# A two-layer fp32 network on one core: both ends of the second layer are rearranged

## The chip, the core and the metric

The kernel runs on one core of a Trainium2 chip. The metric is the device time of the program in microseconds (us), the median of several runs. Lower is better. The engines are called TensorE (PE in the profile), VectorE (DVE), ScalarE (ACT), GpSimd (POOL) and SyncE (SP), which here only issues DMAs.

## The reference

The input x is 16 images of 256 channels by 32 x 32 pixels, fp32. Two layers follow one another; everything is fp32.

```
# layer 0: attention over the 1024 pixels of an image
xn   = group_norm(x, 8 groups) * w + b
q, k, v = split(qkv_w @ xn + qkv_b)            # 4 heads of 64
a    = softmax(q^T k * 64**-0.5)
y    = x + p_w @ (a v) + p_b

# layer 1: depthwise 3x3, linear attention in 15x15 windows, linear MLP
x1   = y + conv3x3_depthwise(y) + conv_b
xw   = windows_15x15(zero_pad(x1))             # 32 -> 45: 9 windows, 5 of them cut
q, k, v = split(xw @ wqkv.T + bqkv)            # 8 heads of 32
q, k = softplus(q / |q|), softplus(k / |k|)
kv   = k^T v * 32**-0.5 ; ksum = sum(k) + 1e-6
o    = (q @ kv) / (q . ksum)
x2   = x1 + o
out  = x2 + (x2 @ fc1.T + bfc1) @ fc2.T + bfc2
```

The MLP has no nonlinearity, so the kernel folds it into one 256 x 256 matrix: M = I + fc1^T fc2^T, with a bias vector.

## The kernel before

`program` calls `layer0` and then `layer1`; between them y lies in HBM (`layer0_out`). Each is one block of five instruction streams, one for each engine, written out by hand: every wait is a `wait_ge` on a semaphore and every engine works strictly in the order of its stream. Images are the outer loop in both layers (`for_images`; first and last ones are written out, the others are a loop on the engines).

Precision: TensorE multiplies fp32r, a shortened fp32. Each operand is therefore split into an upper part (a cast to fp32r, tiles ending in `_u`) and a lower part (value minus upper part, `_l`), and a product is three matmuls: upper x upper, upper x lower, lower x upper.

*End of layer 0.* SyncE (L320 to L325) waits for the last additions of the projection into `yt`, stores `yt` as y[15] and then waits, at L325, until all stores have landed. After that the block ends and all engines meet at a barrier (L147).

*Start of layer 1.* SyncE issues, in this order, `vecs`, `tap`, image 0 into `y_in` (`load`, L1131 to L1135), fc1, fc2, wqkvT, the row of k and v biases (`kvb`), and two small bias rows, all counted on `w_in`. TensorE waits for all six and then computes the fold of fc1 and fc2 into three PSUM slots (`early`; L1179, L1183). ScalarE pads the image (`pad`, L1306), starts the convolution with the centre tap (`begin_conv`, L1314), one half of 128 channels at a time. VectorE adds eight taps (`convolve`, L1523) to the half in the PSUM tile `conv`; the last tap of half 0 writes `x1`, that of half 1 is `last_tap` (L1536) and writes window order. Between the two halves VectorE splits `kvb` and the weights (`kvb_u`, `kvb_rows`, `w_u`, `w_l`; L1631 to L1638; w lies in the storage of `q_f` meanwhile, fc1 in that of `x2`, fc2 in that of `res`). ScalarE brings half 0 into window order and casts x1 to `x1_u` (`upper_x1`, L1324 and L1329), GpSimd makes `x1_l` (`lower_x1`, L1761). VectorE then adds the identity to the fold in PSUM and splits it into `m_u` and `m_l` (L1644 to L1653). TensorE begins the products of image 0 after `w_ready` and both halves of `x1_l`.

*An image of layer 1* gives TensorE this order of work (`PRODUCTS1`): k and v for nine token tiles, q in two halves, then for the image before it the denominators `den`, the folded MLP `mlp` of the image before that, the numerators `num`, and the squares of q (`norm`) and the states (`state`) of its own. These go through three PSUM slots (`SLOTS1`) in turn. The other engines for q: ScalarE Ln of the norm (`q_ln_norm`, L1366), a clamp on GpSimd (`clamp_q`, L1745), Exp on ScalarE (`q_rnorm`, L1373), times q on GpSimd (`normalise_q`, L1751), Exp and Ln on ScalarE (`q_exp_`, `q_soft`, L1377, L1383). For the output: `log_den` and `reciprocal` on ScalarE, `weighted` on VectorE (L1624), `add_attention` on GpSimd (L1757), `upper_x2` on ScalarE (L1423), `lower_x2` on GpSimd (L1766), the folded MLP on TensorE, and `reorder` on ScalarE back to pixel order (L1432). The store follows on SyncE. VectorE also makes the masked tables from the states (`tables`, L1610, L1612).

*The end.* The last image's block has no next image beside it. After it stand the tails: TensorE runs `mlp` of image 14 (24 matmuls), `den` and `num` of image 15 (80 matmuls), `mlp` of image 15 (24). ScalarE first runs both `reorder` of image 14 and then q's Exp and Ln. The quoted lines are ScalarE's tail:

```
            for m in range(CT):
                reorder(tail1, B - 1, m)
            for t in range(CT):
                q_exp_(B - 1, t)
                q_soft(B - 1, t)
            for t in range(CT):
                log_den(tail1, B, t)
                reciprocal(tail1, B, t)
            for t in range(CT):
                upper_x2(B, t)
            for m in range(CT):
                reorder(tail2, B, m)
```

## Time and profile before

| what | value |
|---|---|
| median of 3 runs | 2691.74 us (2691.2 to 2693.57) |
| the profiled execution | 2689.83 us |
| its span | 2688.1 us, granted TensorE clock 0.981 on average |
| layer 0's last DMA issued | at 1862.49 us |
| TensorE's first product of image 0 in layer 1 | at 1906.04 us |
| a steady image of layer 1 | 45.50 us |
| last 89 us (from 2600) | TensorE busy 57.51 us, clock 0.83 |
| busy over the span: PE, DVE, ACT, POOL | 96%, 66%, 73%, 66% |

The span is the time from the first to the last instruction of the profiled execution; about 1.7 us lie around it. All times below count from the start of the span. The profile names a line of the kernel, an engine, an operation and its tiles (out<-in). A figure in brackets behind a row is the idle time of the engine just before it and what ended it.

### The profile page before, as it was taken

The page shows a single profiled execution, that of the slowest core. Times are in us where ns is not written, and L with a number is a line of the kernel's source. Part 1 is how long each engine was busy: PE and PEld are TensorE (multiplying, and loading weights), DVE is VectorE, ACT ScalarE, POOL GpSimd, SP SyncE. Part 2 cuts the span into 40 slices and gives each one's busy share as a digit, 9 for nine tenths or more (in the row PEclk, how much of TensorE's full clock was granted, in tenths as well). Part 3 has the DMA queues.
Part 4 walks back from the last instruction along what each step waited for, and adds up shares of the span by engine and source line. Part 5 has one row for each costly group of instructions (what it writes and reads, how often), then busy time and mean ns, then how long its engine had stood idle before and what let it go on. Part 6 is the DMA issues. An engine that isn't in the chain of part 4 may idle for free. (4 is left out here: it accounts for less than half of the span.)

```text
span 2688.1 us, 37294 instructions
## 1 busy us (share of the span) xinstructions
PE 2572.4 (96%) x12200; PEld 2093.6 (78%) x12200; DVE 1786.5 (66%) x2007; ACT 1960.1 (73%) x2152; POOL 1777.4 (66%) x780
## 2 busy tenths in 40 slices
PE   6999999999999999999999999995799999999995
PEld 5788887888878788787887878884578888888884
DVE  6665656656566665666656566652888888888861
ACT  4777767677776777767777677764478888888873
POOL 3768778687777877778787786866154546464633
PEclk9999999999999999999999999997799999999997
DMA  4333323332333323234232252332001010101000
GB/s 110 77 73 94 84 64 94 84 95 63 85 82 83 108 54 94 78 74 121 47 101 78 62 130 49 82 83 79 32 18 62 31 62 31 62 31 62 31 32 31
DMA packets 56146, 189.36 MB, mean 70 GB/s; under 512 B 8100, under 2 KB 10407, under 8 KB 56103
## 3 DMA queue, kind: packets, MB, share of 16 engines
q1 hardware_dynamic: 56102, 188.80, 25.8%
q8 instruction: 25, 0.41, 0.1%
q14 instruction: 19, 0.15, 0.0%
HBM read 54.55 MB, written 33.55 MB: 33 GB/s over the span
## 5 line engine op out<-in xcount | busy, mean ns | idle before, releaser
L901 POOL TENSOR_TENSOR p_l<-p_f,p_u 128x1024 fp32r<-128x1024 f32 x512 | 1224.2, 2405 | 359.9 <-ACT p_u L571 328.0
L566 ACT ACTIVATE p_f<-slot 128x1024 f32<-128x1024 f32 x512 | 524.4, 1024 | 369.4 <-PE slot L411 364.9
L695 DVE TENSOR_REDUCE neg_max<-slot 128x1 f32<-128x1024 f32 x512 | 608.6, 1221 | 254.1 <-PE slot L383 250.4
L571 ACT CAST p_u<-p_f 128x1024 fp32r<-128x1024 f32 x512 | 538.5, 1052 | 16.2
L425 PE MATMUL av<-p_u,v_on 128*128 128x512 f32 x1024 | 329.4, 403 | 7.4 <-ACT rec L579 3.9
L430 PE MATMUL av<-p_l,v_on 128*128 128x512 f32 x1024 | 322.2, 396 | 3.5 <-POOL p_l L901 3.5
L409 PE MATMUL slot<-qry,key 128*128 128x512 f32 x1024 | 323.8, 397 | 1.4 <-DVE qry L703 1.4
L427 PE MATMUL av<-p_u,v_lo 128*128 128x512 f32 x1024 | 323.4, 397 | 0.0
L411 PE MATMUL slot<-qry,key 128*128 128x512 f32 x1024 | 320.5, 394 | 0.0
L1523 DVE SCALAR_TENSOR_TENSOR conv<-y_pad,tap,conv 128x1024 f32<-128x1024 f32 x224 | 288.2, 1287 | 39.5 <-ACT conv L1314 31.0
L383 PE MATMUL slot<-key,qry 128*128 128x512 f32 x1024 | 288.7, 394 | 4.1 <-DVE v_lo L687 3.1
L430 PEld LDWEIGHTS av<-p_l,v_on 128*128 128x128 f32 x1024 | 192.3, 188 | 51.8 <-POOL p_l L901 4.5
L383 PEld LDWEIGHTS slot<-key,qry 128*128 128x128 f32 x1024 | 193.3, 189 | 50.0 <-DVE v_lo L687 3.5
L425 PEld LDWEIGHTS av<-p_u,v_on 128*128 128x128 f32 x1024 | 185.7, 188 | 58.7 <-issue 16.8
L411 PEld LDWEIGHTS slot<-qry,key 128*128 128x128 f32 x1024 | 193.0, 188 | 46.3
L427 PEld LDWEIGHTS av<-p_u,v_lo 128*128 128x128 f32 x1024 | 192.9, 188 | 45.3
L409 PEld LDWEIGHTS slot<-qry,key 128*128 128x128 f32 x1024 | 190.4, 188 | 48.3 <-DVE qk_l L677 2.2
L677 DVE SCALAR_TENSOR_TENSOR qk_l<-slot,vecs,qk_u 128x1024 fp32r<-128x1024 f32 x64 | 82.2, 1284 | 113.3 <-ACT qk_u L544 113.1
L731 DVE SCALAR_TENSOR_TENSOR yt<-slot,out_bias,yt 128x1024 f32<-128x1024 f32 x32 | 41.1, 1284 | 173.9 <-PE slot L335 173.9
L906 POOL TENSOR_TENSOR o_l<-o_n,o_u 128x1024 fp32r<-128x1024 f32 x31 | 74.5, 2404 | 113.2 <-DVE o_u L717 113.2
L1757 POOL TENSOR_TENSOR x<-x1wb,x 128x1024 f32<-128x1024 f32 x16 | 37.8, 2361 | 165.2 <-DVE x L1624 165.2
L1757 POOL TENSOR_TENSOR x<-x1wa,x 128x1024 f32<-128x1024 f32 x16 | 37.8, 2362 | 163.2 <-DVE x L1624 163.2
(190 smaller groups left out, 4938.5 us busy)
## 6 DMA issues: line engine op xcount, KB each, us to landing
qry<-qk_u SPq DMA_DIRECT2D x128, 256.0 KB, 4.8
key<-qk_u SPq DMA_DIRECT2D x128, 256.0 KB, 4.4
key<-qk_l SPq DMA_DIRECT2D x64, 256.0 KB, 5.1
qry<-qk_l SPq DMA_DIRECT2D x64, 256.0 KB, 4.6
yt<-in_x SPq DMA_DIRECT2D x16, 1024.0 KB, 5.2
layer_out<-yt SPq DMA_DIRECT2D x16, 1024.0 KB, 4.1
y_in<-layer_out SPq DMA_DIRECT2D x16, 1024.0 KB, 4.9
out<-res SPq DMA_DIRECT2D x16, 1024.0 KB, 4.0
```

Source lines behind the costliest of these rows:

```text
L383: mm = nc.tensor.matmul(out[:, n], qry1[:, h % HEADS0, i * P:(i + 1) * P], key1[:, h % HEADS0, n], start=True, stop=True)
L409: nc.tensor.matmul(out[:, n], key1[:, h, jj], qry1[:, h, n], start=True, stop=False)
L411: mm = nc.tensor.matmul(out[:, n], key2[:, s, jj], qry2[:, s, n], start=False, stop=True)
L425: nc.tensor.matmul(av[:, n], upper, p_u[:, r, n], start=(j == 0), stop=False)
L427: nc.tensor.matmul(av[:, n], lower, p_u[:, r, n], start=False, stop=False)
L430: mm = nc.tensor.matmul(av[:, n], upper, p_l[:, r, n], start=False, stop=(j == JT - 1))
L566: nc.scalar.activation(p_f[:, g % WHOLE_RING, :], src[:], ACT.Exp, scale=SCALE).then_inc(it.free, 1)
L571: nc.scalar.copy(p_u[:, g % RING, :], p_f[:, g % WHOLE_RING, :]).then_inc(p_u_ready, 1)
L677: nc.vector.scalar_tensor_tensor(out=qk_l[:, what, :], in0=src[:], scalar=qkv_bias[:, CT * what + pair:CT * what + pair + 1], in1=qk_u[:, ...
L695: nc.vector.tensor_reduce(neg_max[:, i:i + 1], src[:], AX.X, ALU.max, negate=True).then_inc(it.free, 1)
L901: nc.gpsimd.tensor_tensor(p_l[:, g % RING, :], p_f[:, g % WHOLE_RING, :], p_u[:, g % RING, :].bitcast(F32), ALU.subtract).then_inc(p_l_rea ...
L1523: nc.vector.scalar_tensor_tensor(out=image_view(to), in0=y_pad[:, t, dy:dy + SIDE, dx:dx + SIDE], scalar=tap[:, t, 3 * dy + dx:3 * dy + dx ...
```

## The change

What it does, part by part:

- **The seam.** `yt` and the semaphore `y_out` are now made in `program` and outlive `layer0`. SyncE no longer waits for the last store at the end of layer 0; the wait for all stores of y stands in layer 1 ahead of the load of image 1.
- **Loads.** wqkvT is loaded ahead of fc1 and fc2, and each group has a semaphore of its own (`w_in`, `fc_in`, `rows_in`). TensorE's fold waits for fc1 and fc2 alone.
- **Weights.** `w_u` is cast on ScalarE between the two `begin_conv`, `w_l` is made on GpSimd after the constants that v needs. The bias splits on VectorE move behind the last tap.
- **Fold.** ScalarE copies the fold out of PSUM into new SBUF tiles `fold` and `fold_b` ahead of the second half of `x1_u`; VectorE adds the identity and splits it there. TensorE waits for the copies ahead of its first product, for the bias splits (`bias_split`) ahead of `kv 1` of image 0, and for the split fold (`fold_split`) ahead of image 1.
- **Last image.** `clamp_q` and `lower_x2` run on VectorE, and after it `add_attention` and `lower_x2` too. ScalarE's q functions go ahead of the two `reorder` of image 14. The last store is split into two halves of 512 KB.

The diff, cut:

```diff
@@ layer0, sync @@
             sp.dma_start(channel_tiles(y[B - 1]), yt[:]).then_inc(y_out, DMA)
-            sp.wait_ge(y_out, DMA * B)
@@ layer1, sync @@
-            for dst, src in ((fc1_f, channel_tiles(fc1)), (fc2_f, channel_tiles(fc2T)), (w_f, channel_tiles(wqkvT)),
-                             (kvb[:], kv_bias.unsqueeze(0).broadcast_to([P, 2 * C]))):
-                sp.dma_start(dst, src).then_inc(w_in, DMA)
+            sp.dma_start(w_f, channel_tiles(wqkvT)).then_inc(w_in, DMA)
+            sp.dma_start(fc1_f, channel_tiles(fc1)).then_inc(fc_in, DMA)
+            sp.dma_start(fc2_f, channel_tiles(fc2T)).then_inc(fc_in, DMA)
+            sp.dma_start(kvb[:], kv_bias.unsqueeze(0).broadcast_to([P, 2 * C])).then_inc(rows_in, DMA)
...
+            sp.wait_ge(y_out, DMA * B)
             load(1)
...
             store(B - 2)
-            store(B - 1)
-            sp.wait_ge(out_sent, DMA * B)
+            for m in range(CT):
+                sp.wait_ge(out_ready, ORDERS * (CT * (B - 1) + m + 1))
+                sp.dma_start(channel_tiles(out[B - 1])[:, m, :], res[:, m, :]).then_inc(out_sent, DMA)
+            sp.wait_ge(out_sent, DMA * (B + 1))
@@ tensor @@
-            pe.wait_ge(w_in, 6 * DMA)
+            pe.wait_ge(fc_in, 2 * DMA)
...
-            pe.wait_ge(w_ready, 1)
+            pe.wait_ge(fold_out, 3)
+            pe.wait_ge(w_split, 2)
             pe.wait_ge(consts, 1)
...
+                    if first and (what, i) == ("kv", 1):
+                        pe.wait_ge(bias_split, 3)
+                    if early and not first and (what, i) == ("kv", 0):
+                        pe.wait_ge(fold_split, 7)
@@ scalar @@
-            for t in range(CT):
-                begin_conv(0, t)
-            for t in range(CT):
-                upper_x1(0, 0, None, t)
+            begin_conv(0, 0)
+            act.wait_ge(w_in, DMA)
+            nc.scalar.copy(w_u[:], w_f).then_inc(w_split, 1)
+            begin_conv(0, 1)
+            upper_x1(0, 0, None, 0)
+            act.wait_ge(mlp_made, 1)
+            for m in range(CT):
+                nc.scalar.copy(fold[:, m, :], early[m][:, 0:C]).then_inc(fold_out, 1)
+            nc.scalar.copy(fold_b[:], early[2][:, 0:CT]).then_inc(fold_out, 1)
+            upper_x1(0, 0, None, 1)
...
-            for m in range(CT):
-                reorder(tail1, B - 1, m)
-            for t in range(CT):
-                q_exp_(B - 1, t)
-                q_soft(B - 1, t)
+            q_exp_(B - 1, 0)
+            q_soft(B - 1, 0)
+            q_exp_(B - 1, 1)
+            q_soft(B - 1, 1)
+            reorder(tail1, B - 1, 0)
+            reorder(tail1, B - 1, 1)
@@ vector, image @@
+                if last:
+                    clamp_q(b, 0)
                 tables(sl, b, 0)
+                if last:
+                    clamp_q(b, 1)
                 tables(sl, b, 1)
                 tables(sl, b, 2)
+                if last:
+                    lower_x2(b, 0)
+                    lower_x2(b, 1)
...
             for t in range(CT):
                 weighted(tail1, B, t)
+                add_attention(tail1, (B - 1) % 2, t)
+            for t in range(CT):
+                lower_x2(B, t)
@@ gpsimd @@
+            pool.wait_ge(w_split, 1)
+            nc.gpsimd.tensor_tensor(w_l[:], w_f, w_u[:].bitcast(F32), ALU.subtract).then_inc(w_split, 1)
...
-                clamp_q(b, 0)
-                clamp_q(b, 1)
+                if not last:
+                    clamp_q(b, 0)
+                    clamp_q(b, 1)
                 normalise_q(b, 0)
                 normalise_q(b, 1)
-                if not first:
+                if not first and not last:
                     lower_x2(b, 0)
                     lower_x2(b, 1)
             for_images(pool, image)
-            for t in range(CT):
-                add_attention(tail1, (B - 1) % 2, t)
-            for t in range(CT):
-                lower_x2(B, t)
```

How the instructions stand on the engines. Names as in the section on the kernel; `x` is `x1` or `x2`, `q_f` in front of image 0 holds wqkvT. The line numbers of the change are its own.

VectorE at the start of layer 1, before, from the last tap of half 0 on:

```order
L1523 SCALAR_TENSOR_TENSOR x<-y_pad,tap,conv 128x1024 [waits l1_tapped0]
L1631 CAST kvb_u<-kvb 128x512 [waits l1_w_in]
L1632 CAST kvb_rows<-kvb 64x512
L1633 CAST w_u<-q_f 128x1536
L1636 TENSOR_TENSOR kvb_rows<-kvb,kvb_u 64x512 [waits l1_bias_split,l1_w_split]
L1638 TENSOR_TENSOR w_l<-q_f,w_u 128x1536
L1523 SCALAR_TENSOR_TENSOR conv<-y_pad,tap,conv 128x1024 [waits l1_centred]
```

The same engine and place with the change; the second fence begins behind the last tap of half 1:

```order
L1541 SCALAR_TENSOR_TENSOR x<-y_pad,tap,conv 128x1024 [waits l1_tapped0]
L1541 SCALAR_TENSOR_TENSOR conv<-y_pad,tap,conv 128x1024 [waits l1_centred]
L1541 SCALAR_TENSOR_TENSOR conv<-y_pad,tap,conv 128x1024 [waits l1_tapped1] x6
L1554 SCALAR_TENSOR_TENSOR x1wa<-y_pad,tap,conv 128x225 [waits l1_tapped1]
```

```order
L1667 CAST kvb_u<-kvb 128x512 [waits l1_rows_in]
L1668 CAST kvb_rows<-kvb 64x512
L1670 TENSOR_TENSOR kvb_rows<-kvb,kvb_u 64x512 [waits l1_bias_split]
L1675 TENSOR_TENSOR fold<-fold,ident 128x128 [waits l1_consts,l1_fold_out]
L1675 TENSOR_TENSOR fold<-fold,ident 128x128
L1679 CAST m_u<-fold 128x256 [waits l1_fold_split]
L1679 CAST m_u<-fold 128x256
L1682 TENSOR_TENSOR m_l<-fold,m_u 128x256 [waits l1_fold_split]
```

The five splits between the halves are gone; three of them stand behind the last tap, ahead of the fold, whose operands now lie in SBUF, and the two of the weights are on ScalarE and GpSimd.

VectorE from the tables of the last image to the end, before:

```order
L1610 TENSOR_TENSOR kv<-slot_0,head_scale 128x768 [waits l1_kv_ready,slot1_full0]
L1612 SCALAR_TENSOR_TENSOR ks<-slot_0,head_ones 128x384 x2
L1624 TENSOR_TENSOR x<-slot_2,x 128x1024 [waits l1_kv_ready,slot1_full2,l1_rec_ready]
L1624 TENSOR_TENSOR x<-slot_0,x 128x1024 [waits slot1_full0,l1_rec_ready]
L1042 UNCONDITIONAL_BRANCH
```

The same with the change:

```order
L1640 TENSOR_SCALAR q_w<-q_w 128x1024 [waits l1_q_ln]
L1628 TENSOR_TENSOR kv<-slot_0,head_scale 128x768 [waits slot1_full0]
L1630 SCALAR_TENSOR_TENSOR ks<-slot_0,head_ones 128x384 x2
L1640 TENSOR_SCALAR q_w<-q_w 128x1024 [waits l1_kv_ready,l1_q_ln]
...
L1645 TENSOR_TENSOR x_l<-x,x_u 128x1024 [waits l1_kv_ready,l1_x2_u_ready]
L1645 TENSOR_TENSOR x_l<-x,x_u 128x1024 [waits l1_x2_u_ready]
L1658 TENSOR_TENSOR x<-slot_2,x 128x1024 [waits slot1_full2,l1_rec_ready]
L1651 TENSOR_TENSOR x<-x1wb,x 128x1024 [waits slot1_free2]
L1658 TENSOR_TENSOR x<-slot_0,x 128x1024 [waits slot1_full0,l1_rec_ready]
L1651 TENSOR_TENSOR x<-x1wb,x 128x1024 [waits slot1_free0]
L1645 TENSOR_TENSOR x_l<-x,x_u 128x1024 [waits l1_x2_u_ready] x2
```

VectorE has taken over the two clamps, both pairs of lower halves and the two additions; on GpSimd only `normalise_q` is left of them in the last image.

## Rows read from the trace of the kernel before

**Rows 1.** Windows of one steady image: window, length, then busy us of PE, PEld, DVE, ACT, POOL, clock, DMA, GB/s.

```profile
2062.00:2107.50 45.50, 45.39 (x248) 37.67 (x247) 40.10 (x54) 38.83 (x53) 24.40 (x10) 1.00 0.14 50
```

**Rows 2.** Timeline of SyncE at the seam: start, us, engine, line, operation.

```profile
1862.49 0.39 SPq L324 DMA_DIRECT2D layer_out<-yt  x1
1866.95 0.36 SPq L1137 DMA_DIRECT2D vecs<-in_vectors  x1
1867.84 0.46 SPq L1135 DMA_DIRECT2D y_in<-layer_out  x1
```

**Rows 3.** Waits of SyncE at the seam: line, releaser, us in total, times, longest.

```profile
SPq L147 <- DMA layer_out<-yt: 3.6, 1, 3.6
```

**Rows 4.** DMA in 40 slices from 1861 to 1882 us, tenths busy.

```profile
DMA  0000499995000139399999999999999999999800
```

**Rows 5.** Timeline of ScalarE at the start of layer 1.

```profile
1873.17 2.00 ACT L1306 COPY y_pad<-y_in 128x1024 f32<-128x1024 f32 x2 [4.94 <-DMA y_in<-layer_out]
...
1887.04 1.21 ACT L1314 ACTIVATE conv<-y_in,vecs,centre 128x1024 f32<-128x1024 f32 x1 [10.63 <-DVE x L1523]
...
1902.42 1.04 ACT L1329 CAST x_u<-x1wa 128x1024 fp32r<-128x1024 f32 x1 [11.71 <-DVE x1wa L1536]
```

**Rows 6.** Timeline of VectorE at the start of layer 1.

```profile
1869.09 2.08 DVE L1627 TENSOR_SCALAR centre<-tap 128x2 f32<-128x2 f32 x1 [6.68 <-DMA tap<-in_taps]
...
1886.92 0.42 DVE L1631 CAST kvb_u<-kvb 128x512 fp32r<-128x512 f32 x1
...
1888.57 0.69 DVE L1636 TENSOR_TENSOR kvb_rows<-kvb,kvb_u 64x512 fp32r<-64x512 f32 x1
...
1890.96 9.23 DVE L1523 SCALAR_TENSOR_TENSOR conv<-y_pad,tap,conv 128x1024 f32<-128x1024 f32 x7
1900.23 2.15 DVE L1536 SCALAR_TENSOR_TENSOR x1wa<-y_pad,tap,conv 128x225 f32<-128x225 f32 x8
```

**Rows 7.** Timeline of TensorE at the start of layer 1.

```profile
1881.79 9.91 PE L1179 MATMUL slot<-res,x 128*128 128x256 f32 x32 [20.71 <-DMA v<-in_kv_bias]
...
1906.04 0.74 PE L1171 MATMUL slot<-w_u,x_u 128*113 128x512 f32 x1 [10.14 <-POOL x_l L1761]
```

**Rows 8.** Chain that ended last, from 2600 us: start, us, what.

```profile
2605.83 5.70 PE slot L1171 x24
...
2626.82 2.76 POOL q_w L1745
2629.59 4.63 POOL q_w L1751 x2
2634.22 4.60 POOL x_l L1766 x2
...
2638.86 7.17 PE slot L1171 x24
...
2652.19 12.77 PE slot L1259 x80
...
2665.05 1.24 DVE x L1624
...
2673.35 8.56 PE slot L1171 x24
```

**Rows 9.** Source view of L778: duration in ns, minimum/median/maximum.

```profile
L778 DVE TENSOR_TENSOR newton<-rstd x16: 160/2365/2406, 11.2 to 1660.0; 128x2 f32<-128x2 f32 x16
```

**Rows 10.** Source views of L717 and L887: a cast and a subtraction on VectorE.

```profile
L717 DVE CAST o_u<-o_n x32: 678/689/696, 115.1 to 1854.3; 128x1024 fp32r<-128x1024 f32 x32
...
L887 DVE TENSOR_TENSOR o_l<-o_n,o_u x1: 1226/1226/1226, 1855.0 to 1855.0; 128x1024 fp32r<-128x1024 f32 x1
```

**Rows 11.** Timeline of ScalarE in the last image.

```profile
2626.75 1.15 ACT L1373 ACTIVATE q_w<-q_w,unlift 128x1024 f32<-128x1024 f32 x1
```

**Rows 12.** Timeline of VectorE in the last image.

```profile
2630.44 1.01 DVE L1612 SCALAR_TENSOR_TENSOR ks<-slot,head_ones 128x384 f32<-128x384 f32 x2
```

**Rows 13.** Timeline of TensorE: the 80 products of the tail.

```profile
2652.19 7.24 PE L1259 MATMUL slot<-q_s,ks 128*128 128x225 f32 x40 [6.17 <-ACT q_s L1383]
2659.28 5.66 PE L1259 MATMUL slot<-q_s,kv 128*128 128x225 f32 x40
```

More of the change, by code:

```diff
@@ L1019, with layer1 @@
 TAIL2 = [("mlp", 0), ("mlp", 1)]
-def layer1(nc, y, vectors, taps, wqkvT, kv_bias, fc1, fc2T, out):
+def layer1(nc, y, vectors, taps, wqkvT, kv_bias, fc1, fc2T, out, y_out):
     B, C, N = y.shape
@@ L1786, in _ @@
             for_images(pool, image)
-            for t in range(CT):
-                add_attention(tail1, (B - 1) % 2, t)
-            for t in range(CT):
-                lower_x2(B, t)
 def program(nc, x, vectors0, qkv_wT, p_wT, vectors1, taps, wqkvT, kv_bias, fc1, fc2T, out):
     y = nc.dram_tensor("layer0_out", x.shape, F32).ap()
-    layer0(nc, x, vectors0, qkv_wT, p_wT, y)
-    layer1(nc, y, vectors1, taps, wqkvT, kv_bias, fc1, fc2T, out)
+    B, C, N = x.shape
+    with ExitStack() as ctx:
+        yt = ctx.enter_context(nc.sbuf_tensor("yt", [P, C // P, N], F32))
+        y_out = ctx.enter_context(nc.semaphore("y_out"))
+        layer0(nc, x, vectors0, qkv_wT, p_wT, y, yt, y_out)
+        layer1(nc, y, vectors1, taps, wqkvT, kv_bias, fc1, fc2T, out, y_out)
 def kernel(**inputs):
```

66 lines of the change are left out of this document (38 added, 28 removed).

## The prediction, as put on record before the changed kernel had run

> **What bounds the kernel now.** I read the windows first, then the seam between the two layers engine by engine, then the chain of waits over the last 90 us. A steady image of layer 1 takes 45.50 us, of which TensorE is busy 45.39 at full clock [rows 1]. The change touches no instruction of these images, and an engine that is full in them cannot be helped from its side, so the reader should look only at the two ends: the 43 us between layer 0's last store and layer 1's first product, and the last 60 us, where TensorE has waits again.
>
> At the seam, SyncE issues the store of y[15] at 1862.49 and all engines begin layer 1 at 1866.95, when it has landed [rows 2, 3]. The load of image 0, issued at 1867.84, is in when ScalarE starts at 1873.17; of these 5.3 us only the last 3 move data [rows 4]. Then one chain runs: ScalarE pads and begins the convolution (1873.17), VectorE makes 8 taps, 4.0 us of splits of weights and bias (1886.92 to 1890.96), 7 taps and the last tap (to 1902.38), ScalarE rounds x1, GpSimd makes its lower half, and TensorE starts at 1906.04, with 10.14 us of idle time before it put down to that lower half [rows 5 to 7]. The fold of the MLP weights on TensorE ended before this idle time began, so it is not in the chain.
>
> At the end, the chain of waits shows GpSimd normalising q (from 2629.59) and making x2's lower halves (2634.22 to 2638.82), 24 products, a wait until q's table functions have run behind the reordering of image 14 (2652.19), 80 products, then 8.39 us from 2664.96 to the last 24 products at 2673.35 [rows 8].
>
> **The change part by part**, against the profiled execution's own 2689.83 us (span 2688.1; 1.9 us below the median 2691.74 of the runs shown, so the same gain is taken off the median at the end).
>
> 1. *No wait for the last store.* The issue ends at 1862.88 and the wait for the landing, 3.6 us [rows 3], goes. Layer 1 starts about 3.6 us sooner and its first load is issued at about 1864.2. What is late next is the queue: the 1 MB store moves data until slice 9 of the DMA row ends, at 1861 + 10 x 0.525 = 1866.2. The load began to move data 2.0 us after its issue (slice 17, 1869.9) [rows 4], now at 1866.2, just behind the store. I take **3.5 us**. The lower end is 1.4: if the load begins only after the store has landed at 1866.5, it moves data 2.0 us later at the latest, at 1868.5 and not 1869.9. VectorE's `centre`, 2.08 us at 1869.09 [rows 6], ends before the load's arrival at 1869.6 also if it has to wait for one of GpSimd's memsets again, so it is hidden.
>
> 2. *Splits off VectorE's way.* The 4.0 us between the taps of the two halves go [rows 6]. Their cover goes with them: `begin_conv` of the second half, 1.21 us from 1887.04 [rows 5], stood beside the splits and now stands bare; VectorE resumes at 1887.04 + 1.21 + 0.04 = 1888.29 and not at 1890.96. Gain **2.7 us**. The moved work: w_u's cast, 1.6 us (1.5 times the 1.04 of 1024 columns), and three fold copies, about 1.0 us, fit into ScalarE's waits of 10.63 and 11.71 us [rows 5]. w_l, 1.5 x 2.3 = 3.5 us by GpSimd's rate for 1024 columns [rows 8], is done by about 1879, 20 us before its use. In the DMA queue w goes ahead of fc1 and fc2; these no longer wait for the two bias rows, so the fold starts some 3 us sooner and ends about 3 us ahead of the last tap. Were it later, ScalarE's copies would hold x1_u, and TensorE with it: a slack, not a term.
>
> 3. *Bias splits and fold behind the last tap.* They now run on VectorE at the moment at which GpSimd wants to make x1's lower half. The subtraction for kvb_rows starts about 0.75 us after the last tap (two casts at a pitch of 0.33 and a signal) and takes 0.69 [rows 6]; GpSimd becomes ready 1.16 us after it (1900.23 + 2.15 = 1902.38; ScalarE's cast from 1902.42 takes 1.04, and a signal 0.08). If the two cannot run at once it starts 0.3 us late. That they cannot, row L778 shows: an instruction of 128x2 elements with SBUF inputs takes 0.16 us alone and 2.365 at the median, about one GpSimd subtraction [rows 9]. **-0.3 us**; ends of the range 0 and -2.5 (below). The seam gives 3.5 + 2.7 - 0.3 = **5.9 us**, and images 0 to 14 start as much sooner.
>
> 4. *The clamps of the last image on VectorE.* A cast of this size takes 0.69 us [rows 10]; GpSimd needs 2.76 [rows 8]. The first may meet GpSimd's last addition and wait for its end; the delay falls into VectorE's next wait for TensorE. The second begins when ScalarE's Ln ends, at 2626.6, and is done before its result is asked for. So GpSimd can multiply q as soon as ScalarE's first exponential ends, 2626.75 + 1.15 = 2627.90 [rows 11], and not at 2629.59: the pair of 4.63 [rows 8] ends at 2632.6.
>
> 5. *x2's lower halves on VectorE.* Its tables end at 2630.44 + 1.01 = 2631.45 [rows 12]. Two subtractions of 1.23 [rows 10] would end at 2634.05, were VectorE free to start. It isn't, if what L778 shows [rows 9] holds here: GpSimd's second multiplication holds it until 2632.6, and they end at 2635.05. TensorE then starts at 2635.1 and not 2638.86: **3.7 us**. The Trainium skill's page "SBUF — State Buffer", section "Who interferes with whom", states this as a rule: a VectorE instruction with two SBUF inputs and a GpSimd instruction that reads SBUF exclude each other for a whole instruction. By that rule the term is 3.7, without it 4.8.
>
> 6. *q's table functions ahead of the reordering.* ScalarE has them done at about 2635.2, long before the products end. The 80 products now follow the 24 at once: the idle 2652.19 - 2646.03 = 6.2 us goes. The first 40 of the 80 took 7.24 us after that idle time, the other 40 took 5.66 [rows 13]; without the idle time both take 5.66: 1.6 us. Each slot that they need is freed at least 1 us before. **7.8 us**.
>
> 7. *Last addition and lower halves on VectorE.* After the last of the 80: the product with the reciprocal, 1.24 [rows 8], the addition and two lower halves at 1.23 each, and 0.2 of signals: 5.1 instead of 8.39. **3.3 us**. The same work crosses engines twice less, and GpSimd is idle, so nothing excludes anything here.
>
> 8. *Last store in two halves.* The data of a 1 MB store fill slices 4 to 9 of the DMA row, the outer two by half: 2.6 us [rows 4]. The first half goes under the last reordering; of the second, half the data time is left: **1.3 us**.
>
> 9. *The two runs of 24 products* took 7.17 and 8.56 us, against 5.70 in the steady flow [rows 8]: after idle time the engine is granted 1.2 GHz for a while. They still come after idle time: ahead of the first it is 3.7 us shorter than before, ahead of the last 5.1 us and not 8.4; 6.2 were enough to slow the first 40 of the 80 [rows 13]. I take the durations as they are, 0 us; down to -4.3 in total if neither is slowed, up to +3 if both are slow throughout more of it.
>
> Sum: 5.9 + 3.7 + 7.8 + 3.3 + 1.3 = **22.0 us**, 2689.8 - 22.0 = 2667.8, and against the median 2691.7 - 22.0 = **2669.7 us**.
>
> **The rivals.**
> - *The last products are not slowed.* For: the idle time ahead of them is 5.1 us, and the shortest that has a slow start behind it in the rows is 6.2 [rows 13]. Against: that is near. Gain 8.56 - 5.70 = 2.9 more: 2666.8.
> - *VectorE keeps GpSimd out at the seam.* If, when the kvb_rows subtraction ends, VectorE goes on with the fold's additions, casts and subtractions, GpSimd waits for all of them, some 2.2 us more: 2671.9. For: they stand ready. Against: GpSimd has been waiting and should come first; then VectorE's fold is late, which its idle time in image 0 covers.
> - *The load waits for the store's landing:* 2.1 us back, 2671.8. Against: the loads that follow image 0's fill the DMA row without a gap [rows 4], so one does not hold the next.
> - *The seam still waits.* If the end of a layer's block holds for an outstanding DMA whatever the program says, the change doesn't do there what it says: 3.5 back, 2673.2. Against: SyncE's stream has a wait of its own for it there, at L325, which explains the 3.6 us [rows 3] alone.
> - *Slower than before.* The steady images grow. VectorE's large instructions with two SBUF inputs (L1590, L1564) now run while GpSimd rests; a start of image 1 in another phase between the two could put one of them behind a GpSimd instruction in every image. The price is up to one GpSimd instruction, 2.3 us [rows 8], in each of 15 images, and it decides from 22.0 / 15 = 1.5 us an image on: 2691.7, up to 2669.7 + 15 x 2.3 = 2704. Against: TensorE fills the image [rows 1] and VectorE is idle 5.4 us in it, so a shift is absorbed.
>
> **How the numbers follow.** Chances: the sum as worked out, within 2 us, 0.60; fast last products 0.12; the seam's port 0.10; the load behind the landing 0.10; the seam still waits 0.03; slower 0.015; the rest, misses of several small terms, 0.035. The range 2664.8 to 2674.6 takes in 2666.8 and 2 us of small terms below it, and above it the port and the load together (2674.0). About 0.2% (5.4 us) is what a measurement of this kernel can tell from no change; only the slower rival and a gain lost at both ends reach it: faster 0.97, same 0.015, slower 0.015.
>
> **What would show it.** At the seam: layer 1's first instruction about 0.5 us after the store's issue ends, `y_pad` at about 1869.7, VectorE's taps 1.3 us apart between the halves, and TensorE's first product near 1900.1. In steady images 45.5 us, unchanged. At the end: GpSimd's last instruction is the second multiplication of q, VectorE's lower halves start with its end, no idle time between 24 and 80 products, 5.1 us ahead of the last 24. Wrong would be: a steady image other than 45.5, a wait for fold copies ahead of x1_u, or ScalarE late with q's tables.

## The result and the profile after

The changed kernel takes 2669.34 us in the median (2667.43 to 2671.26, 4 runs) against 2691.47 us (2690.1 to 2693.57, 4 runs) for the kernel before on the same chip: ratio 0.9917 [0.9906, 0.9929], 22.1 us less. The profiled execution has a span of 2669.5 us against 2688.1.

Layer 0 is no help in comparing two executions. None of its instructions ahead of its last store changed, yet that store is issued at 1862.49 us in the profile before and at 1864.68 after, at 1863.42 in a second profile of the changed kernel (`again` below), and over all kernels below anywhere from 1861.5 to 1865.25. So I count from that issue (+ in what follows). From there to the end it is 825.6 us before and 804.8 after: **20.8 us** are the change's in these two executions.

| stretch | before | after | gained | forecast |
|---|---|---|---|---|
| store's issue to `y_pad` | 10.68 | 8.03 | 2.65 | 3.5 |
| `y_pad` to TensorE's first product | 32.87 | 30.29 | 2.58 | 2.4 |
| first product to ScalarE's squares of image 0's k (L1402) | 16.60 | 15.96 | 0.64 | 0 |
| image 0 to 1, same point | 40.37 | 40.35 | 0.0 | 0 |
| image 1 to 2 | 44.27 | 46.05 | **-1.78** | 0 |
| the 13 images behind it | 590.8 | 590.92 | -0.1 | 0 |
| from image 15's k squares to the end | 90.02 | 73.22 | 16.80 | 16.1 |

A steady image is as long as before [rows 1], and TensorE as full (one row of the windows; columns as there):

```profile
2212.35:2257.85 45.50, 45.40 (x249) 37.74 (x249) 39.86 (x52) 38.53 (x53) 24.54 (x11) 1.00 0.13 46
```

**The seam.** SyncE's timeline, to compare with [rows 2]:

```profile
1864.68 0.40 SPq L323 DMA_DIRECT2D layer_out<-yt  x1
...
1865.89 1.25 SPq L1139 DMA_DIRECT2D tap<-in_taps  x1
1867.19 0.56 SPq L1136 DMA_DIRECT2D y_in<-layer_out  x1
```

Layer 1 starts +0.81 us behind the issue, not +4.46: the whole wait of 3.65 us is gone. But issuing `tap` takes 1.25 us where it took 0.42, so `y_in` is issued at +2.51 and not at +1.7. The next rows, to compare with [rows 6], show VectorE's gap between the two halves, and then VectorE and GpSimd behind the last tap:

```profile
1885.26 1.28 DVE L1541 SCALAR_TENSOR_TENSOR x<-y_pad,tap,conv 128x1024 f32<-128x1024 f32 x1
1886.58 1.21 ACT L1324 ACTIVATE conv<-y_in,vecs,centre 128x1024 f32<-128x1024 f32 x1 [9.23 <-DVE x L1541]
1887.82 2.61 DVE L1541 SCALAR_TENSOR_TENSOR conv<-y_pad,tap,conv 128x1024 f32<-128x1024 f32 x2 [1.28 <-ACT conv L1324]
...
1899.94 0.69 DVE L1670 TENSOR_TENSOR kvb_rows<-kvb,kvb_u 64x512 fp32r<-64x512 f32 x1
...
1900.40 2.45 POOL L1802 TENSOR_TENSOR x_l<-x1wa,x_u 128x1024 fp32r<-128x1024 f32 x1 [7.74 <-ACT x_u L1339]
1900.66 2.54 DVE L1675 TENSOR_TENSOR fold<-fold,ident 128x128 f32<-128x128 f32 x2
```

The gap is the 1.28 us forecast. GpSimd's lower half begins while VectorE subtracts and takes 2.45 us instead of 2.35, so it is held 0.1 us. Then it is VectorE that stands: two additions that take 0.49 us when nothing is in their way (`low_dve` below) take 2.54 and end at 1903.20, just behind GpSimd's instruction (1902.85). Two instructions of VectorE were ready, and the waiting GpSimd came first.

**The tail.** VectorE's clamps and lower halves, GpSimd's last instructions, and TensorE's starts of 24, 80 and 24 products, to compare with [rows 8, 13] (from the timelines of three engines):

```profile
2620.92 1.31 DVE L1640 TENSOR_SCALAR q_w<-q_w 128x1024 f32<-128x1024 f32 x1 [1.68 <-ACT q_w L1376]
2624.87 0.69 DVE L1640 TENSOR_SCALAR q_w<-q_w 128x1024 f32<-128x1024 f32 x1 [0.85 <-ACT q_w L1376]
2629.82 3.27 DVE L1645 TENSOR_TENSOR x_l<-x,x_u 128x1024 fp32r<-128x1024 f32 x2 [0.15 <-DVE ks L1630]
...
2626.18 4.69 POOL L1792 TENSOR_TENSOR q_w<-q_f,q_w 128x1024 f32<-128x1024 f32 x2 [4.50 <-ACT q_w L1383]
...
2633.15 0.79 PE L1176 MATMUL slot<-x_u,m_u 128*128 128x512 f32 x1 [5.89 <-DVE x_l L1645]
2640.72 5.58 PE L1265 MATMUL slot<-q_s,ks 128*128 128x225 f32 x40
2646.16 5.67 PE L1265 MATMUL slot<-q_s,kv 128*128 128x225 f32 x40
2656.81 0.79 PE L1176 MATMUL slot<-x_u,m_u 128*128 128x512 f32 x1 [4.98 <-DVE x_l L1645]
```

And the end of the chain of waits (start, us, what):

```profile
2640.88 10.96 PE slot L1265 x80
...
2651.93 1.24 DVE x L1658
...
2653.19 1.22 DVE x L1651
2654.41 2.35 DVE x_l L1645 x2
...
2656.81 7.86 PE slot L1176 x24
```

The first clamp takes 1.31 us beside GpSimd's last addition, the second 0.69, and the pair of lower halves 3.27 instead of 2.46: the first of them takes 2.14 us and the second 1.21, and the pair ends 2.22 us behind GpSimd's second multiplication (2630.87), as two subtractions do that could not start before it. TensorE has no idle time between the 24 and the 80 products.

### The profile page after: what moved, and what is told of

Read it like the earlier page. It is cut to its first block and busy times, and to the rows that moved or that the text cites. A ratio compares the mean times of both kernels' runs of the same rounds, so it can differ in the third digit from the quotient of the medians.

```text
span 2669.5 us, 37296 instructions
## 1 busy us (share of the span) xinstructions
PE 2573.8 (96%) x12200; PEld 2094.6 (78%) x12200; DVE 1794.1 (67%) x2013; ACT 1962.5 (74%) x2156; POOL 1762.7 (66%) x773
```

## The experiments

In the tables `y_pad`, `y_in` and "first product" count from the last store's issue, "image 1" is the distance from ScalarE's squares of k in image 1 to those in image 2, and "tail" runs from those in image 15 to the end of the span. Ratios are to the kernel before in runs on the same chip. The first four ran together.

**The changed kernel once more, and its parts apart.** `again` is the changed kernel. `seam_only` is the kernel before with this alone:

```
-            sp.wait_ge(y_out, DMA * B)          # end of layer0
...
+            sp.wait_ge(y_out, DMA * B)          # layer1, ahead of load(1)
             load(1)
```

`head_only` is the changed kernel with the tail of before (clamps, lower halves, last addition, ScalarE's order, store). `tail_only` is the kernel before with that tail changed.

> The changed kernel once more, with more rounds, as the base for the other runs. Theory: between the execution profiled before and the one profiled after, layer 1 is 20.7 us shorter from the issue of the last y store on, 2.2 us of layer 0 are drift between executions (the store went out at 1862.49 and at 1864.68 us), and 1.8 us were lost in image 1, where TensorE's clock fell in one profile and not in the other. If so, here the seam (store issue to TensorE's first product) takes 38.3 us within 0.3, the tail (from the 24 products in the last image to the end of the span) 65.5 within 1, and the two other stretches may differ by 2 us from either profile; the median is 20 to 24 us below the kernel before. Rival: the 1.9 us lost between image 0 and the last image belong to the changed kernel; then image 1 to 2 takes 46.05 us again, not 44.3.

> The kernel before with the wait for the last y store taken out and nothing else (the wait stands ahead of the load of image 1). Theory: the block starts 0.81 us after the store's issue instead of 4.46, but SyncE needs longer for the issue of tap (1.25 instead of 0.42 us) while the store's data move, so image 0 arrives 2.65 us sooner and TensorE's first product comes 2.65 us sooner, 40.9 us after the store's issue instead of 43.55. Rival, the prediction's 3.5 us: the long issue of tap was chance, the first product comes 40.1 us after the store's issue. Median 2 to 4 us below the kernel before.

> The changed kernel with its last image and tails put back as before: only the start of layer 1 is changed. Theory: the parts add up, so the seam takes 38.3 us (5.2 less than before) and the tail is that of the kernel before, 82.3 us from the last image's 24 products to the end of the span; the median is 4 to 6 us below before. Rival: the start shifts the phase of the images against each other and loses part of it again by the end; then the stretch from the first product to the last image's 24 products is over 699.8 us by as much.

> The kernel before with the last image and the tails of the changed one. Theory: the seam takes 43.55 us as before, the tail 65.5 us within 1 instead of 82.3; median 16 to 18 us below before, and with the head alone it adds up to the whole. Rival: the tail gains only together with the head; then less than 15.

| kernel | median us | ratio | `y_pad` | first product | image 1 | tail |
|---|---|---|---|---|---|---|
| again | 2670.11 | 0.9905 [0.989, 0.9921] | +8.73 | +39.00 | 46.02 | 73.48 |
| seam_only | 2694.18 | 1.0 [0.9987, 1.0013] | +8.27 | +41.14 | 44.27 | 100.11 |
| head_only | 2687.05 | 0.9979 [0.9964, 0.9993] | +8.12 | +38.40 | 46.01 | 90.78 |
| tail_only | 2672.68 | 0.9923 [0.9909, 0.9936] | +10.72 | +43.59 | 44.26 | 72.64 |

The tail alone gives 17.4 us in its profile (90.02 to 72.64) and almost all of the gain in time: 19.8 us between the medians, more than the 16 to 18 expected. The seam without its wait starts TensorE 2.4 us sooner, and head_only 5.15 us; the splits and the fold are worth 2.6 of the difference (`y_pad` to first product 32.87 us in seam_only, 30.28 in head_only). But head_only also carries the loss in image 1, and seam_only doesn't. `again` has that loss too (46.02), so it is the changed kernel's, as its rival said. `again` misses its 38.3 within 0.3: its load is issued at +2.52 like the other's, and its pads start 0.7 us later. In the nine profiles of kernels that issue this load at +2.5, the pads start between +8.03 and +8.73, in six of them by +8.12.

The miss is seam_only's time: 2.4 us sooner at the seam, and no faster. Its eleven times lie in two groups, five from 2688.1 to 2690.2 and six from 2694.2 to 2699.7, four of these above 2699. The profiled execution is of the upper group, and shows what lengthened it (TensorE's timeline, columns as in [rows 13]):

```profile
2653.41 10.87 PE L1258 MATMUL slot<-q_s,ks 128*128 128x225 f32 x40 [6.17 <-ACT q_s L1382]
2664.14 10.85 PE L1258 MATMUL slot<-q_s,kv 128*128 128x225 f32 x40
...
2660.00:2670.00 10.00, 10.00 (x39) 9.59 (x39) 0.26 (x1) 3.14 (x3) 0.00 (x0) 0.50 0.01 2
```

The last row is a window, with the granted clock at 0.50. Behind the same idle time of 6.17 us as in [rows 13], all 80 products ran at 1.2 GHz and took 21.6 us instead of 12.8. The 24 products ahead took 8.6 us instead of 7.2; with the 8.8 us more for the 80 that makes up the 10.1 us by which this tail is longer than the one before, to 0.1 us. The kernel before has the same tail, and three of its 17 times beside these four kernels lie above 2695 us, as does one of head_only's seven. So in this execution, and by their times presumably in those, the idle time that the change takes away cost more than its own length: no time of the changed kernel is more than 2 us above its median. Why the clock stayed low in one execution and not in the other was not found.

**The tail's pieces undone, one at a time.**

```
 # undo_q: ScalarE
-            q_exp_(B - 1, 0) ... q_soft(B - 1, 1); reorder(tail1, B - 1, 0); reorder(tail1, B - 1, 1)
+            reorder(tail1, B - 1, 0); reorder(tail1, B - 1, 1); q_exp_(B - 1, 0) ... q_soft(B - 1, 1)
 # undo_lower: VectorE and GpSimd
-                if last: lower_x2(b, 0); lower_x2(b, 1)       # VectorE
-                if not first and not last:                    # GpSimd
+                if not first:
 # norm_dve: q's second half by VectorE
+                if last (behind lower_x2): q_w[:, 1, :] = q_f[:, 1, :] * q_w[:, 1, :]   # VectorE
-                normalise_q(b, 1)                             # GpSimd, last image
```

> The changed kernel with ScalarE's last functions in the order of before: both reorderings behind the 24 products first, then q_exp and q_soft of both halves. Everything else as in the changed kernel. Theory (the order is worth the idle and the clock): TensorE stands about 6.2 us ahead of the 80 products again, and these run partly at the lower clock, so from the start of the first 24 products to the end of the 80 it takes about 26.1 us as before instead of 18.7, and the time is 7.4 us more than with the changed kernel (ratio to the kernel before 0.994 instead of 0.991). Rival A (the gain came from the clamps and lower halves on VectorE, which are still there): 0 to 2 us more. Rival B (the idle also decides at which clock the 80 products run, as a profile of the kernel with the seam alone has shown, 21.7 us for them instead of 12.8): 7 us more in some executions and up to 16 more in others, so its times lie in two clusters some 10 us apart.

> The changed kernel with the two lower halves of image 14's x2 back on GpSimd, behind its two multiplications of q. The clamps stay on VectorE. Theory (prediction, item 5): GpSimd's multiplications end at 2630.87 in the changed kernel's profile and two subtractions of 2.32 us follow, so TensorE's 24 products start 2.35 us later than now (31.5 us behind the start of the 24 products before them instead of 29.2), and the time is 2.4 us more, the rest of the 3.9 us gained there being the clamps'. Rival (the shorter wait of the 80 products hides it, since q is ready before the 24 products end either way): it can't, TensorE takes the 24 products first in both; so a figure under 1.5 us would speak against the chain as read.

> The changed kernel with the multiplication of q's second half in the last image moved from GpSimd to VectorE, behind the two lower halves. It takes GpSimd off the port while VectorE subtracts. Theory (the two lower halves took 3.27 instead of 2.46 us because GpSimd's second multiplication held the port until 2630.87): VectorE's pair takes 2.4 to 2.5 us, TensorE's 24 products start 0.8 us earlier (28.4 us behind the 24 products before them instead of 29.2), and the 80 products still find q ready; the time is 0.8 us less. Rival A (the pair is as long without GpSimd, so the 0.8 us is something else's): no difference. Rival B (q's second half now comes late, since VectorE multiplies 1.23 us behind its subtractions and ScalarE needs 2.1 us more): TensorE idles ahead of the 80 products; by the rows q_s is ready 4 us before the 24 products end, so this would need more than 4 us.

| kernel | median us | ratio | 24 to 24 products | those to the last 24 | tail |
|---|---|---|---|---|---|
| changed (its profile) | 2669.34 | 0.9917 | 29.25 | 23.66 | 73.22 |
| undo_q | 2676.37 | 0.9946 [0.9933, 0.996] | 29.24 | 31.89 | 80.71 |
| undo_lower | 2672.79 | 0.9923 [0.991, 0.9937] | 31.63 | 23.95 | 76.02 |
| norm_dve | 2668.69 | 0.9911 [0.9898, 0.9925] | 28.33 | 23.91 | 72.66 |

undo_q loses 7.2 to 7.5 us of tail against the two profiles of the changed kernel (73.22 and 73.48): the forecast 7.4. It has the idle time of 6.17 us ahead of the 80 products again; they take 13.1 us. None of its five times lies 10 us off (2676.1 to 2680.2), so rival B's second group was not seen; five are too few to exclude it. The order of ScalarE's functions is worth 7.2 to 7.5, and rival A falls. undo_lower starts the 24 products 2.38 us later, against 2.35 expected, and its tail is 2.5 to 2.8 us longer. norm_dve shows the exclusion by taking GpSimd away (VectorE and GpSimd, and TensorE's start):

```profile
2623.64 2.37 POOL L1795 TENSOR_TENSOR q_w<-q_f,q_w 128x1024 f32<-128x1024 f32 x1 [4.50 <-ACT q_w L1383]
2627.28 2.36 DVE L1645 TENSOR_TENSOR x_l<-x,x_u 128x1024 fp32r<-128x1024 f32 x2 [0.15 <-DVE ks L1630]
2629.55 1.22 DVE L1727 TENSOR_TENSOR q_w<-q_f,q_w 128x1024 f32<-128x1024 f32 x1
...
2629.69 0.79 PE L1176 MATMUL slot<-x_u,m_u 128*128 128x512 f32 x1 [4.97 <-DVE x_l L1645]
```

The same pair on the same tiles takes 2.36 us with GpSimd at rest and 3.27 beside it, and TensorE starts 0.92 us sooner. Some 0.25 us is lost again before the last 24 products. In time it is 0.7 us below the changed kernel's median, too little to tell.

**The seam's pieces.**

```
 # seam_wait: end of layer0, on the changed kernel
+            sp.wait_ge(y_out, DMA * B)
 # y_first, in words: SyncE issues load(0) ahead of vecs and tap; ScalarE waits for the vectors behind pad(0, 0), pad(0, 1)
 # low_dve: VectorE, behind its two bias casts; GpSimd keeps lower_x1(0, 0, 0) only
+            dve.wait_ge(x1_u_ready, CT)
+            nc.vector.tensor_tensor(x1_l[:, 1, :], x1w[0][:, 1, :], x1_u[:, 1, :].bitcast(F32),
+                                    ALU.subtract).then_inc(x1_l_ready, 1)
```

> The changed kernel with one line back: the first layer waits for its last store (y_out) before it ends. Splits, fold and tail as in the changed kernel. Theory (the wait and the splits are worth 2.65 and 2.6 us on their own, and the fall of the clock in image 1 depends on when its idle comes, not on what is there): the pads start +10.7 us after the last store's issue instead of +8.1 to +8.7, TensorE's first product at +41.0 instead of +38.4, and the time is 2.65 us more than the changed kernel's if image 1 again takes 46.0 us, 0.8 us more if image 1 is back at 44.3 us. Rival (the later splits and fold themselves cost the 1.8 us in image 1): image 1 takes 46.0 us here too. Rival (the load waits for the store's landing either way): pads at +8.7 and no difference.

> The changed kernel with the load of the first image issued ahead of vecs and tap, and ScalarE's wait for the vectors behind the two pads. Issue of y_in at +0.81 us behind the last store's issue instead of +2.51. Theory A (the load starts when it is issued, some 5.5 us from issue to landing): the pads start at +6.4 instead of +8.0 to +8.7, TensorE's first product 1.7 us earlier. Theory B (the load's packets stand behind the store's, whose last ones leave at about +3.9 in the changed kernel, and the load's first at +4.7): 0.8 us earlier. Theory C (tap and vecs now stand behind 1 MB on the queues and come last, behind the pads): the first multiplication by the centre tap starts later than now by up to 1 us although the pads are earlier. The time: 0.8 us less by B.

> The changed kernel with the lower half of the first image's second channel half (x1_l of half 1, 2.45 us on GpSimd, which ends TensorE's last wait at the seam) taken by VectorE, right behind its two copies of the bias and ahead of its subtraction. Theory: VectorE starts it when ScalarE's upper half is there, about 1900.35 in the changed kernel's profile, and takes 1.23 us as its other subtractions of this size, so TensorE's first product comes 1.25 us earlier (store's issue to first product 37.1 to 37.7 us instead of 38.3 to 39.0), and the time falls by 1.2 us unless image 1's clock changes. Rival (it is held by the port as the two lower halves of the tail were, 3.27 for two, or by the first half's GpSimd subtraction): gain 0.4 us or less.

| kernel | median us | ratio | `y_in` issued | `y_pad` | first product | image 1 | tail |
|---|---|---|---|---|---|---|---|
| changed (its profile) | 2669.34 | 0.9917 | +2.51 | +8.03 | +38.32 | 46.05 | 73.22 |
| seam_wait | 2672.94 | 0.9931 [0.9917, 0.9944] | +5.31 | +10.88 | +41.17 | 46.02 | 73.48 |
| y_first | 2670.22 | 0.9919 [0.9906, 0.9933] | +0.82 | +7.88 | +38.24 | 46.01 | 73.25 |
| low_dve | 2665.74 | 0.9905 [0.989, 0.992] | +2.53 | +8.04 | +37.06 | 44.27 | 72.43 |

The wait for the store is worth 2.85 us of profile. With it back image 1 still takes 46.02 us, so the loss there comes with the new splits and not with the earlier start (seam_only has the start alone, and 44.27). Issuing the load 1.7 us sooner brings the pads from +8.03 to +7.88, 0.15 us, which is within what the nine profiles differ by; theory A falls, and most of B's 0.8 with it. C's delay is not seen: from `y_pad` to the first product it is 30.36 us against 30.29. Two sets of windows lay the same three stretches, from +2.4 us on, side by side (the last two figures are the DMA engines' busy share and GB/s), y_first first, then the changed kernel:

```profile
1864.80:1865.60 0.80, 0.00 (x0) 0.00 (x0) 0.00 (x0) 0.00 (x0) 0.65 (x2) 0.50 1.09 297
1865.60:1866.40 0.80, 0.00 (x0) 0.00 (x0) 0.00 (x0) 0.00 (x0) 0.80 (x1) 0.50 0.97 189
1866.40:1867.20 0.80, 0.00 (x0) 0.00 (x0) 0.00 (x0) 0.00 (x0) 0.80 (x1) 0.50 0.87 261
```

```profile
1867.08:1867.88 0.80, 0.00 (x0) 0.00 (x0) 0.00 (x0) 0.00 (x0) 0.65 (x2) 0.50 0.99 374
1867.88:1868.68 0.80, 0.00 (x0) 0.00 (x0) 0.00 (x0) 0.00 (x0) 0.80 (x1) 0.50 1.44 266
1868.68:1869.48 0.80, 0.00 (x0) 0.00 (x0) 0.22 (x1) 0.00 (x0) 0.80 (x1) 0.50 0.65 128
```

The two move about the same there, 0.60 and 0.61 MB, and the engines are busy from 0.65 up: the earlier issue adds no bytes. The Trainium skill's page "DMA: Bandwidth & Descriptors" says in the section "Queues, rings and completion order" that each DMA engine takes the descriptors of a queue in the order of its ring. By that a load issued at once still starts behind the store's last rows on each engine; the equal sums agree with it, though the windows don't say whose bytes they are.

The packets in the profile's DMA view say more. In order: y_first from its store's issue to +4.8 us, with the store's time to landing; the changed kernel from +3.74 to +4.02, and from a wider view its store's time to landing; the kernel before from +5.3 to +6.4 and from there to +7.2.

```profile
DMA packets 310, 1.20 MB, mean 251 GB/s; under 512 B 16, under 2 KB 16, under 8 KB 310
layer_out<-yt SPq DMA_DIRECT2D x1, 1024.0 KB, 5.0
...
DMA packets 217, 0.07 MB, mean 244 GB/s; under 512 B 202, under 2 KB 202, under 8 KB 217
layer_out<-yt SPq DMA_DIRECT2D x1, 1024.0 KB, 4.2
...
DMA packets 416, 0.02 MB, mean 15 GB/s; under 512 B 416, under 2 KB 416, under 8 KB 416
...
DMA packets 17, 0.07 MB, mean 87 GB/s; under 512 B 0, under 2 KB 0, under 8 KB 17
```

The store is 256 packets of 4 KB, and so is the load; the rows of `tap` and `vecs` are under 512 B. In y_first 294 large packets have begun by +4.8, so the load moves data before the store has landed at +5.0. It is not held by the small rows either, which stand behind it there (432 small packets from +6.4 to +7.8, 16 before). In the changed kernel the load's first 15 packets go between +3.74 and +4.02, just behind the last of the store's. In the kernel before they go from +6.4 on.

low_dve does what it should: TensorE's first product comes 1.26 us sooner than in the changed kernel.

```profile
1897.18 1.23 DVE L1670 TENSOR_TENSOR x_l<-x1wa,x_u 128x1024 fp32r<-128x1024 f32 x1 [0.44 <-ACT x_u L1339]
...
1898.56 0.74 PE L1176 MATMUL slot<-w_u,x_u 128*113 128x512 f32 x1 [6.87 <-DVE x_l L1670]
...
1899.16 0.49 DVE L1678 TENSOR_TENSOR fold<-fold,ident 128x128 f32<-128x128 f32 x2
```

And it does more: image 1 is back at 44.27 us, and the time is 4.4 us below `again`'s and 4.5 below y_first's, which ran beside it; from the last store's issue to the end of the span low_dve takes 801.1 us and the changed kernel 804.8.

**What image 1 loses.** In every kernel so far with the new splits but low_dve, VectorE stands 0.54 us ahead of `v_cut` in image 1 (0.15 in the three with the old splits), TensorE idles some 1.3 us a little later, and then the granted clock falls (changed kernel: VectorE's and TensorE's timelines, the profile's DMA view of 1971 to 1972 us, and a window with the granted clock at 0.72):

```profile
1971.15 1.51 DVE L1582 TENSOR_TENSOR v_cut<-v,cut_mask 128x1300 f32<-128x1300 f32 x1 [0.54 <-DVEq L1611]
...
1976.45 1.95 PE L1232 MATMUL slot<-q_w,head_ones 128*128 128x512 f32 x4 [1.28 <-DVE x L1658]
1981.42 1.96 PE L1232 MATMUL slot<-q_w,head_ones 128*128 128x512 f32 x4 [0.78 <-DVE x L1658]
...
q14 instruction: 1, 0.01, 3.0%
...
1987.00:1991.00 4.00, 3.03 (x16) 2.94 (x17) 3.04 (x6) 3.74 (x5) 3.87 (x2) 0.72 0.00 0
```

In that microsecond a transfer of instructions is on the queues. It starts at 1971.80, though, 0.65 us after `v_cut` has begun, and 0.65 to 0.94 us after it in the other seven profiles with this gap: it marks the place, and is not itself what VectorE waited for. low_dve has one VectorE instruction more, no such transfer there, no gap above 0.15 us and no fall. To part the instruction from the work, `one_more` adds an instruction that does nothing:

```
+            nc.vector.memset(spare[:], 0.0)
             nc.vector.tensor_scalar(centre[:], tap[:, :, 4], 1.0, None, ALU.add)...
```

> The changed kernel with one tiny instruction more on VectorE (a memset of a column that nothing reads, while VectorE waits for tap), so that VectorE's stream is as long ahead of image 0 as in low_dve; all other work, and the hold of the fold behind GpSimd's lower half, stay. What it tests: every kernel with the new head lost 0.54 us on VectorE ahead of v_cut in image 1, where a transfer of the queue q14 instruction stood in the same microsecond; TensorE then idled 1.28 instead of 0.88 us behind it, and the clock fell in image 1 (46.0 instead of 44.3 us); low_dve had neither. Theory (a load of VectorE's instructions falls on this place, and one instruction moves it): VectorE's gap ahead of v_cut is 0.15 us or less, TensorE's idle 0.9 us, image 1 takes 44.3 us, and the time is 1.8 us less than the changed kernel's with the first product no earlier (+38.3 to +39.0). Rival (the shorter VectorE work at the seam mended it in low_dve): image 1 takes 46.0 us and the time is the changed kernel's.

It measured 2669.34 us, 0.9909 [0.9896, 0.9923], first product +38.61, image 1 45.62 us:

```profile
1969.81 1.51 DVE L1583 TENSOR_TENSOR v_cut<-v,cut_mask 128x1300 f32<-128x1300 f32 x1
...
1975.12 1.96 PE L1233 MATMUL slot<-q_w,head_ones 128*128 128x512 f32 x4 [0.90 <-DVE x L1659]
1980.09 1.95 PE L1233 MATMUL slot<-q_w,head_ones 128*128 128x512 f32 x4 [0.78 <-DVE x L1659]
1986.64 0.57 PE L1251 MATMUL slot<-v,k_w 128*128 128x130 f32 x3 [2.58 <-DVEq L1636]
...
1986.18:1990.18 4.00, 3.54 (x18) 3.22 (x19) 3.26 (x6) 3.74 (x4) 4.00 (x2) 0.69 0.00 0
```

Half of the theory holds. One instruction more took the gap away, and the instruction transfer from that place with it: the gap is not VectorE's work. That VectorE waited for instructions there fits, but no row shows it. And the gap was worth 0.4 us, not 1.8. The clock still fell, behind idle times of 0.90, 0.78 and 2.58 us that agree with low_dve's to 0.02 us, where the clock stayed at 2.4 GHz (low_dve's rows: the three starts, and the window that lies as far behind its squares of k as the one above, with the granted clock at 1.00 and not 0.69):

```profile
1971.92 1.96 PE L1232 MATMUL slot<-q_w,head_ones 128*128 128x512 f32 x4 [0.88 <-DVE x L1658]
1976.89 1.96 PE L1232 MATMUL slot<-q_w,head_ones 128*128 128x512 f32 x4 [0.78 <-DVE x L1658]
1983.45 0.68 PE L1250 MATMUL slot<-v,k_w 128*128 128x130 f32 x4 [2.59 <-DVEq L1635]
...
1982.98:1986.98 4.00, 3.53 (x22) 3.11 (x23) 3.70 (x7) 3.74 (x4) 4.00 (x2) 1.00 0.00 0
```

So the idle time alone does not decide, and neither does the gap. What does was not found. The Trainium skill's page "TensorE: Matmul & The Clock Gate", section "Part 1: The HAM clock gate", says that the chip's look at TensorE's activity runs freely, whatever the program does, so where a stretch of work falls in it shifts the moment of a change. Executions with equal idle times and different clocks are what that would give; no run here shows it by itself.

**The three together.** `best` is y_first, low_dve and norm_dve in one kernel.

> The changed kernel with y_first, low_dve and norm_dve together. Theory (they touch different stretches and add): the first product at +36.9 to +37.0 us behind the last store's issue, image 1 at 44.3 us, the last image's products 0.8 us earlier: 1.3 + 1.8 + 0.8 + 0 to 0.2 us, so about 4 us less than the changed kernel, ratio to the kernel before 0.990 or less. Rival (the place of the instruction load moves again with the added instructions, and with it the clock in image 1 or elsewhere): 2 us or less gained.

2666.12 us (2665.63 to 2666.75, 4 runs), 0.9898 [0.9883, 0.9913]: first product +36.94, image 1 44.27, tail 72.39. That is 4.0 us below `again`, as expected, though the parts don't add: the 0.9 us of norm_dve is there ahead of the 24 products (28.34), yet the tail is no shorter than low_dve's 72.43, since low_dve had 23.15 us from there to the last 24 and best has 23.71. best and low_dve can't be told apart. All eight of their times (2664.4 to 2667.1) lie below all eight of the changed kernel's (2667.4 to 2671.7), though these ran at other times; low_dve is the smaller edit.

## Why the prediction was right, and where it wasn't

The time came out 0.4 us from the forecast, and the waits that were to go went, but not every step held. That the number is so close is in part luck: the profiles give 20.8 us and not 22.0. The seam gave 0.7 us less than forecast and image 1 lost 1.8; against that the tail gave 0.7 more and image 0 0.6, and the rest of the 22.1 between the medians is within what layer 0's own length varies.

1. *No wait for the last store:* forecast 3.5, measured 2.65 (1.95 in `again`). The wait went as said, and the load's data begin just behind the store's, at about +3.8 where 1866.2 means +3.7. Two steps failed. "Its first load is issued at about 1864.2" did, since issuing `tap` took 1.25 us instead of 0.42; but y_first shows that this cost next to nothing, as a load issued at +0.82 lets the pads start no sooner than +7.88. The step that mis-sized the term is "the load began to move data 2.0 us after its issue (slice 17, 1869.9)". In the kernel before its 4 KB packets go from 1868.9 on, 17 of them by 1869.7, so the start moved from +6.4 to +3.8, 2.6 us, and not from +7.4. The rival in which the load waits for the landing priced this at 2.1 us, and its mechanism is refuted: in y_first the load moves data before the store has landed.
2. *Splits off VectorE's way:* 2.7 forecast, 2.68 measured from half to half; TensorE never waited for ScalarE's copies of the fold.
3. *Bias splits behind the last tap:* -0.3 forecast, -0.1 measured; the subtraction and GpSimd's instruction overlap by 0.23 us in the rows, and it lasts 0.1 us longer than alone. The rival "VectorE keeps GpSimd out" is refuted by the fold's 2.54 us: here the engine that was already waiting went first.
4. and 5. *Clamps and lower halves:* 3.7 forecast, 3.92 measured. Without the exclusion it would have been 4.8, and norm_dve shows the missing 0.92. The Trainium skill's page "SBUF — State Buffer", section "Who interferes with whom", has it as a rule that a VectorE instruction with two SBUF inputs and a GpSimd instruction that reads SBUF exclude each other. By the 3.27 and 2.36 us of the same pair, the trace agrees with it.
6. *q's functions first:* 7.8 forecast, 7.41 from the 24 products' start to the 80's end. The idle time went (6.2) and the 80 are 1.8 us shorter; the 24 ahead of them took 7.74 instead of 7.17, which is item 9's. undo_q loses 7.2 to 7.5 again.
7. *Last addition and lower halves:* 3.3 forecast, 3.42. 
8. *Store in halves:* 1.3 forecast, 1.35 (start of the last reordering to the end, 6.1 and 4.75 us). Items 7 and 8 are read from the profile alone; neither was undone.
9. *The two runs of 24 products:* taken as they were, 0; they came to -0.6 and +0.7. The rival "the last products are not slowed" is refuted: behind 4.98 us of idle time they take 7.86.
10. *Not foreseen:* image 1's 1.8 us. The prediction named "a steady image other than 45.5" as what would be wrong, and treated images 0 and 1 as steady ones. They aren't: TensorE idles in both, so a clock fall and a late VectorE reach the end. 0.4 us of it are VectorE's gap; the rest is the clock's, whose cause stays open. It is not the slower rival, whose images were to wait for GpSimd, all 15 of them. And 0.6 us were gained in image 0, where 9 products and not 12 went at the lower clock (0.63 us each, against 0.39 behind them). That is chance in part: over the profiles with the new splits this stretch takes 15.6 to 16.6 us, against 16.6 in two of the three with the old ones and 16.3 in the third.

The prediction also priced the idle time ahead of the 80 products at what one profile showed, 6.2 + 1.6. In the one profile that has them at 1.2 GHz throughout, they cost 8.8 us more.

## What to carry to other kernels

Count both profiles from one event just ahead of the first change, or an unchanged layer's own drift (up to 3.8 us between the kernels here) hides in every term. TensorE's idle time near the end was worth more than its length, 7.2 to 7.5 us for 6.2: fill it first, here by putting functions whose inputs are ready ahead of those that wait for products. When the engines' order is settled, look for instructions of GpSimd that end a wait alone: the same subtraction takes half the time on VectorE (1.23 us against 2.45), and started the moment the input was there it gave 1.26 us.

## What the hardware showed

- The same idle time gives different clocks. Behind 6.17 us, the 80 products took 12.8 us in one profile, 13.1 in another, 21.6 in a third; behind idle times equal to 0.02 us image 1 kept its clock in one kernel and lost it in another.
- VectorE can stand 0.4 us longer ahead of one instruction than its work explains: 0.54 instead of 0.15 us in eight profiles, each with a transfer of instructions that starts 0.65 to 0.94 us after that instruction has. One VectorE instruction more in front of it removed both. What it waited for is not shown.
- A load queued behind a 1 MB store starts as the store's packets end: issued at +0.82 or at +2.51 us, it let the work begin at +7.88 or +8.03.
- A DMA issue that takes 0.42 us alone takes 1.25 us behind a 1 MB store that is still moving, whichever small load comes second (1.25 for `tap`, 1.29 for `vecs` in y_first).
- Between VectorE and GpSimd the waiting one went next, in the one place where it shows: GpSimd lost 0.1 us to a running VectorE subtraction, and VectorE then 2.05 us to GpSimd's.
